# Masking by TensorE in a sparse layer's attention, and a first attention's tail woven into the second's start

### What does this kernel compute?

```
x = ln(x + attn0(x))        # A: linear attention with rope, relu features
x = ln(x + xattn0(x, ctx))  # B: softmax attention, one wide head, Wq Wk and Wv Wproj can be folded
x = ln(x + ffn0(x))         # C: the sparse layer, below
x = ln(x + attn1(x))        # D: softmax attention, 16 heads
x = ln(x + xattn1(x, ctx))  # E: causal cross attention; keys and values come from ctx
x = ln(x + moe(x))          # 16 experts, 4 per token, and shared experts

def ffn0(x):                # only the 15 highest-weighted tokens of each sequence are processed
    hn = rmsnorm(x_sel, ln1)
    q, k = rope(heads(hn @ wq), pos), rope(heads(hn @ wk), pos)
    sc = einsum(q, k) / sqrt(16) + m_sel        # mask of the selected tokens
    a = softmax(sc)
    x1 = x_sel + (a @ v) @ wo
    x2 = x1 + gelu(rmsnorm(x1, ln2) @ w1) @ w2
    ...                                         # times the weight, put back
```

### Which lines change?

- The waits for the second part of the constants: GpSimd's goes to its first `a_power_`, VectorE's to its first `a_kvm_`.
- The fold: its four parts go, one each, into the last four iterations of A on TensorE (`b_fold_`, called by `chained` at the end of an iteration).
- ScalarE leaves out the last three `a_final_` of A's drain (`left`) and does them behind B's iterations 1, 2 and 3 (`a_rest_`). VectorE waits for A's end before B's first write to X.
- C's attention: the mask is kept in bf16 with a bf16 identity `c_unit`; TensorE adds it by a product of both onto the scores in each bank. VectorE takes the maximum from PSUM and, for r = 0, 2 and 3, writes maximum minus score to SBUF. For r = `SHIFT` = 1 ScalarE does that, head by head, from PSUM. The transpositions work on these, and the eviction behind them is the exponential of minus its input. GpSimd has no step left in it. The table for the exponential is loaded by a one-element step ahead.
- Order in C: unit 6 (bank 4) and the first transposition stand ahead of the second tile's scores; units 7 and 8 go between the later steps; the units behind are numbered one further, so `LATE_KV` is 13.

```diff
-LATE_KV = 12
+LATE_KV = 13
+SHIFT = 1
...
-def pipelined(eng, stages, start=0, stop=B, peel=0):
+def pipelined(eng, stages, start=0, stop=B, peel=0, left=0):
...
-    for i in range(stop, stop + deepest):
+    for i in range(stop, stop + deepest - left):
         iteration(i)
...
-def chained(eng, rounds):
+def chained(eng, rounds, also=None):
...
+        if also is not None:
+            also(i)
...
-        c_msk = [A(S) for _ in range(TILES)]
+        c_msk = [A(S // 2).bitcast(BF16) for _ in range(TILES)]
+        c_unit = A(S // 2).bitcast(BF16)
...
+        def late_bank(u):
+            return bank[(5, 6, 4, 3, 5)[u - 11]]
...
-            pool.wait_ge(l_const, 16)
...
                 if t.peeled and t.b == 0:
+                    pool.wait_ge(l_const, 16)
                     pool.wait_ge(a_ready, 1)
...
-                if k:
-                    for g in range(TILES):
-                        for r in range(NQ):
-                            pool.wait_ge(d_max.sem, d_max.tile(g, 2 * r + 2))
-                            v = c_S[g][0:S, QH * r:QH * (r + 1), :]
-                            pool.tensor_tensor(v, v, c_mx[g][0:S, QH * r:QH * (r + 1)].unsqueeze(2)
-                                               .to_broadcast([S, QH, S]), ALU.subtract).then_inc(c_sub, 1)
...
+            def b_fold_(i):
+
+                part = i - B
+                if part < 0:
+                    return
+                if part == 0:
+                    pe.wait_ge(l_bw, 64)
+                    wait_end(pe, a_qkb)
+                if part == KC:
+                    wait_end(pe, a_vb)
+                o, wl, wr = ((bank[1], b_wq, b_wk), (bank[2], b_wv, b_wp))[part // KC]
+                k = part % KC
+                m = product(o[:, k * D:(k + 1) * D], [wl[:, e, k * P:(k + 1) * P] for e in range(KC)],
+                            [wr[:, e, :] for e in range(KC)])
+                if k == KC - 1:
+                    m.then_inc(b_fold.sem, 1)
+
+            chained(pe, [[(a_nd_, 4), (a_kv_, 3), (a_qkp_, 0), (a_atp_, 4), (a_vp_, 1), (a_op_, 4)]], b_fold_)
...
+                        pe.matmul(bank[4 * g + r][0:S, 2 * k * S:2 * (k + 1) * S], c_qT[g][part, k, :],
+                                  c_kx[g][part, k].rearrange("p a b -> p (a b)"), start=k == 0, stop=False)
+                for r in range(NQ):
+                    pe.matmul(bank[4 * g + r][0:S, 0:QH * S].rearrange("p (a b) -> p a b", a=QH), c_unit[0:S],
+                              c_msk[g][0:S].unsqueeze(1).to_broadcast([S, QH, S]), start=False, stop=True)\
+                      .then_inc(d_sp.sem, 1)
...
             c_scores_(0)
+            e_k_(6, bank[4])
+            e_v_(6, bank[4])
+            c_pT_(0, 0)
             c_scores_(1)
-            for r in range(NQ):
+            for r in range(1, NQ):
                 c_pT_(0, r)
+            c_pT_(1, 0)
             c_pv_(0)
-            c_pT_(1, 0)
             c_pT_(1, 1)
-            e_k_(6, bank[3])
+            e_k_(7, bank[3])
             c_back_(0)
             c_pT_(1, 2)
+            e_v_(7, bank[3])
             c_pT_(1, 3)
-            e_v_(6, bank[3])
+            e_k_(8, bank[2])
             c_pv_(1)
-            e_k_(7, bank[2])
+            e_v_(8, bank[2])
             c_back_(1)
-            e_v_(7, bank[2])
...
-            pipelined(act, [(a_final_, 8), (a_osq_, 5), (a_fTc_, 3), (a_sq_, 1), (a_relu_, 2), (a_atc_, 4)])
+            pipelined(act, [(a_final_, 8), (a_osq_, 5), (a_fTc_, 3), (a_sq_, 1), (a_relu_, 2), (a_atc_, 4)], left=A_LEFT)
...
+            def a_rest_(i):
+                if 0 < i <= A_LEFT:
+                    a_final_(turn(B - 1 - A_LEFT + i))
...
+            act.activation(c_st[0][0:S, 8:9], c_arg[0][0:S, 0, 0:1], ACT.Exp)
...
+            def c_shift_(g):
+                act.wait_ge(d_max.sem, d_max.tile(g, 2 * SHIFT + 2))
+                for i in range(QH):
+                    at = QH * SHIFT + i
+                    m = act.activation(c_S[g][0:S, at, :], bank[4 * g + SHIFT][0:S, i * S:(i + 1) * S], ACT.Identity,
+                                       bias=c_mx[g][0:S, at:at + 1], scale=-1.0)
+                m.then_inc(d_exp.sem, NQ)
...
-                act.copy(c_pT[g][0:S, QH * r:QH * (r + 1), :],
-                         bank[4 * g + r][0:S, 0:QH * S].rearrange("p (a b) -> p a b", a=QH)).then_inc(d_pTc.sem, 1)
+                act.activation(c_pT[g][0:S, QH * r:QH * (r + 1), :],
+                               bank[4 * g + r][0:S, 0:QH * S].rearrange("p (a b) -> p a b", a=QH), ACT.Exp,
+                               scale=-1.0).then_inc(d_pTc.sem, 1)
...
+            e_copy_(6, bank[4])
             for g in tiles:
...
+                c_shift_(g)
+                for r in range(NQ):
+                    c_pTc_(g, r)
+                    if g == 1 and r == 0:
+                        c_oTc_(0)
                     if g == 1 and r == 2:
...
+                        e_copy_(7, bank[3])
...
+                    if round == B_ and t.b == 0:
+                        wait_end(dve, normed)
...
-            dve.wait_ge(l_const, 16)
             dve.wait_ge(a_ready, 8)
...
+                if t.peeled and t.b == 0:
+                    dve.wait_ge(l_const, 16)
...
+            dve.tensor_copy(c_unit[0:S], ident[0:S, 0:S])
...
-                    dve.tensor_tensor(c_S[g][0:S, QH * r:QH * (r + 1), :],
-                                      bank[4 * g + r][0:S, 0:QH * S].rearrange("p (a b) -> p a b", a=QH),
-                                      c_msk[g][0:S].unsqueeze(1).to_broadcast([S, QH, S]), ALU.add)\
-                       .then_inc(d_max.sem, 1)
...
+                    dve.tensor_reduce(mx, s_, AX.X, ALU.max).then_inc(d_max.sem, 2 if r == SHIFT else 1)
+                    if r != SHIFT:
+                        dve.wait_ge(d_max.sem, d_max.tile(g, 2 * r + 1))
+                        dve.tensor_tensor(c_S[g][0:S, QH * r:QH * (r + 1), :], mx.unsqueeze(2).to_broadcast([S, QH, S]), s_,
+                                          ALU.subtract).then_inc(d_max.sem, 1)
```

74 lines of the change are left out of this document (27 added, 47 removed).

### What does the profiler show before the change?

The page is one execution under the profiler, slowest core; times in us unless marked ns, Lnnn a source line. Parts: engine busy times, 40 slices in busy tenths (PEclk is TensorE's granted clock), DMA queues, the critical chain, the costliest instruction groups (busy, mean ns, idle before and its releaser), DMA issues.

```text
span 891.6 us, 21329 instructions
## 1 busy us (share of the span) xinstructions
PE 812.5 (91%) x6466; PEld 663.1 (74%) x6467; DVE 543.2 (61%) x1608; ACT 509.6 (57%) x1348; POOL 457.4 (51%) x609
## 2 busy tenths in 40 slices
PE   5989679998898999998999987999889999999995
PEld 2666569875687788877677765555889999999963
DVE  3788727857413788888877899586233333333325
ACT  2556445544524888888888866310555565556524
POOL 4988511201306465544456542777766555555545
PEclk9999989999799999999999999999999999999998
DMA  9620011000007999994611001637576555655556
GB/s 308 203 69 12 13 42 43 25 25 13 13 21 244 316 279 336 298 295 139 249 38 35 8 33 37 243 136 251 168 109 104 94 93 96 97 92 93 97 75 250
DMA packets 86645, 113.52 MB, mean 127 GB/s; under 512 B 8224, under 2 KB 77600, under 8 KB 86048
## 3 DMA queue, kind: packets, MB, share of 16 engines
q1 hardware_dynamic: 71392, 90.49, 33.7%
q0 software_dynamic: 14448, 19.34, 13.4%
q10 hardware_dynamic: 720, 2.63, 0.8%
HBM read 48.40 MB, written 64.05 MB: 126 GB/s over the span
## 4 chain that ended last, share of the span: by engine, by line
PE 57%; DVE 12%; POOL 11%; ACT 8%; issue 8%; DMA 4%; SPq 0%; DVEq 0%; ACTq 0%; POOLq 0%
PE bank L1044 39%; POOL grid L948 7%; PE bank L1520 4%; ACT arena L1871 4%; PE bank L1057 3%; PE bank L1493 3%; PE bank L1530 1%; DMA const<-in_const 1%; PE bank L1388 1%; ACT arena L1882 1%; POOL arena L894 1%; DMA arena<-ys 1%; DMA ys<-arena 1%; DVE arena L2416 1%; DVE arena L2006 1%
## 5 line engine op out<-in xcount | busy, mean ns | idle before, releaser
L1044 PE MATMUL bank<-arena 128*128 128x256 f32 (+6 forms) x1028 | 276.6, 403 | 13.8 <-ACT arena L1669 8.7
L1044 PEld LDWEIGHTS bank<-arena 128*128 128x128 f32 (+1 forms) x1028 | 175.5, 190 | 71.4 <-issue 38.1
L1004 POOL DMA_INDIRECT ys<-arena x79 | 123.1, 1558 | 95.1 <-DVE arena L2535 74.5
L1044 PEld LDWEIGHTS bank<-arena,rows 128*128 128x128 f32 x1264 | 153.5, 192 | 8.6 <-ACT arena L1910 3.2
L1044 PE MATMUL bank<-arena,rows 128*128 128x128 f32 x1264 | 155.8, 276 | 2.5 <-ACT arena L1910 2.5
L1871 ACT ACTIVATE arena<-bank,arena 128x128 f32<-128x128 f32 x384 | 114.0, 420 | 5.7 <-DVE arena L2416 5.6
L1920 ACT COPY rows<-arena 128x1024 f32 x79 | 82.6, 1045 | 33.3 <-issue 24.4
L2524 DVE TENSOR_TENSOR arena<-arena,bank 128x256 f32<-128x256 f32 x79 | 33.3, 422 | 106.1 <-ACT arena L1905 105.6
L853 POOL TENSOR_TENSOR lr<-mv,const 128x1 f32<-128x1 f32 x48 | 9.1, 191 | 171.8 <-DVE mv L1957 171.8
L1882 ACT COPY arena<-bank 128x512 f32<-128x512 f32 x128 | 79.8, 624 | 21.1 <-PE bank L1520 20.2
L1520 PE MATMUL bank<-const,arena 128*128 128x128 f32 x512 | 80.5, 280 | 12.4 <-ACT arena L1882 9.6
(11 more groups left out here) (291 smaller groups left out, 1455.2 us busy)
## 6 DMA issues: line engine op xcount, KB each, us to landing
grid<-arena SPq DMA_DIRECT2D x1, 37264.0 KB, 133.9
arena<-in_f_w SPq DMA_DIRECT2D x18, 768.0 KB, 6.8
arena<-grid SPq DMA_DIRECT2D x79, 137.0 KB, 2.6
arena<-ys SPq DMA_DIRECT2D x8, 512.0 KB, 7.8
inT<-in_ctxT SPq DMA_DIRECT2D x30, 128.0 KB, 2.0
X<-in_x SPq DMA_DIRECT2D x1, 2048.0 KB, 15.7
arena<-in_c_w SPq DMA_DIRECT2D x2, 1024.0 KB, 5.4
ys<-arena SPq DMA_DIRECT2D x1, 2048.0 KB, 10.3
```

Of the source, the lines that this page charges most:

```text
L1004: pool.indirect_dma_start(ys, bass.IndirectOffsetOnAxis(ap=number, axis=0), s_y[t.ring(YR)], None, compute_op=ALU.add).then_inc(l_sy[t.rin ...
L1044: m = pe.matmul(o, lhs[k], rhs[k], start=k == 0, stop=k == n - 1)
```

### How fast was the old version?

| | us |
|---|---|
| three timed executions | 892.79, 896.87, 896.17 (median 896.17) |
| the profiled execution, its time | 893.42 |
| its span, first to last instruction | 891.6 |
| TensorE / VectorE / ScalarE / GpSimd busy | 812.5 / 543.2 / 509.6 / 457.4 |
| opening and A | 0 to 110 |
| B | 117 to 182 |
| C | 182 to 264, its attention 220 to 241 |
| D, E | 264 to 550 |

### What was predicted before the run?

TensorE, busy 91% of the span, was taken as the bound. Terms 2.05 + 6.0 + 3.0 + 1.5 - 0.15 = 12.4 us gave 881.0 (profiled execution) or 883.8 (median); forecast 882.5 us, range 877 to 889.

### What happened to the run time?

The kernel now needs 1.6% less time.

| | before | after |
|---|---|---|
| timed executions, median (range) | 896.36 (892.79 to 896.87) | 881.75 (880.16 to 882.75) |
| the profiled execution, its time | 893.42 | 882.08 |
| its span | 891.6 | 880.3 |
| ratio of the times | | 0.984, 95% interval 0.981 to 0.987 |

The kernel became 14.6 us faster at the medians, and the span of the profiled execution shrank by 11.3 us; 882.5 us had been predicted. The lines of the changed kernel are shown as its own source counts them: L1040 has the products (L1044 before), L1053 the transpositions, L1294, L1297 and L1307 scores, masks and transpositions of the sparse attention, L1653 the copies of the transposed tiles, L1693 A's normalisations.

What follows compares the result with a forecast made beforehand.

Steps and rivals of the forecast that it cites:

- The path: All three changed places lie on one serial path, so a microsecond won there should move the end by one.
- Opening: Kernel start: VectorE's bias-add no longer waits for the second constants and starts 2.05 us earlier; bounds 0 to 2.1.
- Turn: From attention A to B: B's first transposition of probabilities comes 6.0 us earlier; bounds 3 and 8.
- The step that charged the fold in full to the drain: A's last tiles: the first three fold parts lengthen the drain in full, 3 × 0.92 = 2.75 us.
- Sparse attention: Sparse layer, from scores to the output transposition: 18.25 us of work and waits, 3.0 us gained.
- Third unit: Next layer's ramp: one key/value unit less between its first steps gains 1.5 us; bounds 0.5 and 2.1.
- The small identity: An added copy of the small identity, below 0.26 us, entered in the sum as -0.15 us.
- no window below 1.00 behind: Sign of being right: after ScalarE's first B copy, near 109.6 us, the granted clock never falls below 1.00.
- The falling clock in the attention: Rival: the clock still falls in the sparse attention, costing 4.4 us, so 887 us; chance 0.17.
- the turn gives little: Rival: late normalisations delay B's first maximum and half of the 6.0 us is lost, 885.5 us; chance 0.12.
- The slower case: Rival: the clock stays at 1.2 GHz through the sparse attention and beyond, 899.7 us; chance 0.03.
- The opening does what it says: Answers a rival: the second input tile or GpSimd's power waits for transfers, 2 us missing, 884.5 us; chance 0.08.

Runs made afterwards that it cites:

- opening_alone: The kernel before with only the two waits for the second part of the constants moved; 894.89 us, ratio 0.9985.
- turns_64: The changed kernel with 64 constant 128x128 transpositions in one piece ahead of unit 3 behind B; 887.42 us, ratio 0.9910.
- fold_behind: The changed kernel with the fold back in one piece behind A's last output product, three normalisations still left for later; 882.52 us, ratio 0.9852.
- two_units: The changed kernel with two key/value units in the sparse attention, as before, and one more behind it; 883.44 us, ratio 0.9857.
- none_left: The changed kernel with no normalisation left for later, the fold still in four parts; 891.11 us, ratio 0.9947.
- turn_alone: The kernel before with only the fold in four parts and three normalisations left for later; 888.16 us, ratio 0.9916.
- attention_alone: The kernel before with only the sparse layer's changes: mask by TensorE, shift, exponential at the eviction, third unit; 888.81 us, ratio 0.9919.
- changed_again: The changed kernel run once more without an edit; 880.79 us, ratio 0.9833.

### Why was the prediction right, and where it was not?

**The path.** That all three places lie on one serial path is what the table of landmarks and the three partial kernels show: a gain once made is still there at the next landmark, until a drop of the clock takes a piece of it back. Between the two traces compared nothing of it was lost to a transfer with a start of its own: the last gathering took 0.8 us more, and the wait for the experts' first tile from `grid` was 0.5 less (1.79 for 2.31). Over all fourteen traces that wait is not so steady: 1.8 to 2.3 us in ten, 3.5 to 3.9 in four, of kernels with the change and without.

**Opening: 2.05 predicted, 2.29 measured** (2.14 alone). The bias-add was forecast near 10.15 us and came at 9.94, GpSimd's first power at 13.8 or later and came at 13.54; the moved wait found its constants there. By the time alone this part could not have been told from nothing.

**Turn: 6.0 predicted, 6.2 measured between the landmarks** (6.3 between opening_alone and turns_64, which have no drop in A). The step that charged the fold in full to the drain was right: against the first bias-add the last output product stands at 95.87 us in turns_64, whose drain holds no drop, and at 93.03 with the fold behind, 2.84 us for 2.75. So was the 1.45 us from the last square to the copy (1.36); the 6.0 us from there to the first transposition were 5.5. That the copy, forecast at 109.6, came at 109.63 is in part luck: the forecast starts from rows of an execution that had lost some 0.4 us to the drop at 50 us, which did not come again, and the clock fell in A's drain instead, for 0.8 (copy 99.69 behind the first bias-add with the drop, 98.86 without). What the working said of the fold could have been carried one step further: a part charged in full to the path wins nothing, and fold_behind shows that it did not.

**Sparse attention: 3.0 predicted, 4.18 measured.** The waits, 1.1 us, were right (1.15). The mis-sized terms are those of the work. Most of the 1.2 us is the units'. A unit was taken at 1.06 + 1.03 = 2.1 us, the durations of its two groups; but the next group starts before the end of the last is over, and from start to start a unit takes 0.89 + 0.87 us (214.75, 215.64, 216.51 above). Three units are 5.5 us by their starts, not 6.3, and the 32 transpositions 3.7, not 4.0. Four masks take 0.86 us, 0.22 each, where 0.2 was taken: 0.1 us too little for the eight.

**Third unit: 1.5 predicted, 1.9 measured** between the sparse attention and the second transposition; in two_units it is 1.8. What it costs where it is put in was taken as its whole work, 2.1, and is 0.8: two waits for VectorE, 0.83 and 0.51, stand there without it. Its net value is 0.9 us.

**The small identity, -0.15:** nothing of that size can be seen between the landmarks.

**What failed:** "no window below 1.00 behind" the first copy. The clock drop that the prediction looked for in the sparse attention did not come in any of the traces with the new attention, and in turns_64 the reason for which it might have come did not act. Besides the two places where it was low before as well, it came at two others behind the copy, 1.45 us at 200 us and about 1.5 us at 640 us, and at neither of them had the change altered what TensorE does. The prediction priced a low clock in the turn and from the attention on, and put it at nothing at the pauses elsewhere. The experts' first tile shows it. Before and after, the same products behind nearly the same pause:

```profile
652.91 1.13 PE L1044 MATMUL bank<-arena 128*128 x4 [0.58 <-DVE arena L2524]
653.88 1.95 PE L1044 MATMUL bank<-arena,rows 128*128 128x128 f32 x16
```

```profile
639.42 1.12 PE L1040 MATMUL bank<-arena 128*128 x4 [0.72 <-DVE arena L2551]
640.38 3.43 PE L1040 MATMUL bank<-arena,rows 128*128 128x128 f32 x16
```

The sum then stands so. At 603 us the gain is 13.33; with the 1.45 of the drop at 200 us it would be 14.8, where 12.4 had been predicted. The 2.4 that were missing are 1.2 of the attention, 0.4 of the ramp, 0.2 each of opening and turn, 0.15 of the identity and 0.2 from stretches held for unchanged. The two drops (1.45 and 1.47) and the last gathering (0.56) took 3.5 us of the 14.8, and 11.3 us are left in the profiled execution. So the profiled execution came 1.1 us above the 881.0 of the sum, and 881.75 for 882.5 is two errors that nearly cancel, not a sum in which each term was right. The 14.6 us between the medians, 11.8 to 17.1 by the interval, can't tell the 12.4 of the sum from the 14.8 of the landmarks.

**The rivals.** The falling clock in the attention (0.17) is out, by windows and by turns_64. That the turn gives little is out, but none_left shows how near its mechanism is: with the three normalisations back ahead of B the first transposition of probabilities comes 9.2 us later than in the changed kernel. The slower case needed the low clock to stay, and nothing shows that (its 899.7 us would be 3.5 us over 896.2, 0.4% and not "over 0.5%"). The opening does what it says.

### What carries over to other kernels?

Move off the critical engine's queue whatever stands between the last step of one stage and the first of the next and is not needed by it (three normalisations were worth about 7 us here), and ask of work that is interleaved whether it goes into a wait or in front of one: behind the product it cost the drain what it was to save, ahead of it most of it was free. Size work by the distance from start to start, not by the durations of the groups, which overlap. A pause of TensorE can have a second price, the clock behind it: try to fill it, and before believing a gain of 2 us, look in the traces for drops at places that the change did not touch.

### What did the runs show of the hardware?

- Seven microseconds of nothing but float32 transpositions keep the granted clock at 1.00, 0.112 us each (turns_64, one trace).
- Executions of the same instructions differ in where the granted clock falls: behind the same pause (about 1.78 and 0.81 us idle, two transpositions between them) the 16 products of 512 columns took 5.34 us in turn_alone, attention_alone and none_left, 6.79 in the changed kernel and 8.09 in changed_again. One drop costs 0.4 us in the middle of A and 0.8 to 1.2 in its drain (copy against the first bias-add), where TensorE also waits, and 1.4 to 2.8 us where it is busy.
- Between the timed executions of one kernel, which lie up to 7.7 us apart, the mean granted clock and the time go together: beside none_left the kernel before took 899.59 us at 0.977 and 892.92 at 0.986. A few drops more or less, and the wait for `grid`, are of that size; that they are the whole of it is not shown.
- In the three traces of kernels with the old sparse attention the clock falls in it each time; in the eleven with the new one never. With the unit in the selection's pause it fell there in none of three; without it in six of eleven, so three could still be chance.
- bf16 mask products of 480 columns over 120 rows take 0.22 us each from start to start, four in 0.86.
